# Eight filler products on TensorE, a new order of steps on every engine, and weight sums split between additions

**Profiler page.** The page is one execution under the profiler, slowest core; times in us unless marked ns, Lnnn a source line. Parts: engine busy times, 40 slices in busy tenths (PEclk is TensorE's granted clock), DMA queues, the critical chain, the costliest instruction groups (busy, mean ns, idle before and its releaser), DMA issues.

```text
span 171.5 us, 3142 instructions; the slowest of 8 cores (167.8 to 171.5 us)
## 1 busy us (share of the span) xinstructions
PE 147.1 (86%) x1158; PEld 109.6 (64%) x1158; DVE 127.9 (75%) x315; ACT 100.2 (58%) x178; POOL 50.6 (30%) x58
## 2 busy tenths in 40 slices
PE   0069999999563879999999999999997999999992
PEld 0047789995351467878766644444536999998871
DVE  6566999936996568995999673266889979999523
ACT  3123555976100027556548889999792687994740
POOL 4550000848998000232222000002730280403300
PEclk9999999999998589999999999999999999999999
DMA  5999436440000000000000000000000000000001
GB/s 123 234 283 334 162 131 161 139 122 2 0 4 0 0 0 0 0 0 4 11 0 0 4 2 15 0 4 0 2 4 2 0 4 0 2 0 4 0 0 61
DMA packets 3565, 7.79 MB, mean 45 GB/s; under 512 B 349, under 2 KB 2462, under 8 KB 3230
## 3 DMA queue, kind: packets, MB, share of 16 engines
q1 hardware_dynamic: 3550, 7.59, 15.0%
HBM read 6.49 MB, written 1.10 MB: 44 GB/s over the span
## 4 chain that ended last, share of the span: by engine, by line
PE 54%; POOL 15%; DVE 14%; ACT 7%; issue 5%; DMA 2%; DVEq 0%; POOLq 0%; ACTq 0%
PE ps L498 13%; PE ps L390 5%; ACT probs L747 5%; PE ps L394 5%; PE ps L391 4%; PE ps L514 4%; POOL sp L869 3%; PE ps L564 3%; PE ps L555 3%; POOL z L850 2%; POOL w1g L835 2%; PE ps L616 2%; POOL fr L835 2%; DMA x_in_sb<-in_x 2%; DVE inv L1193 2%
## 5 line engine op out<-in xcount | busy, mean ns | idle before, releaser
L1019 DVE TENSOR_REDUCE smax<-ps 128x2 f32<-128x1024 f32 x32 | 37.2, 1219 | 6.0 <-PE ps L514 5.8
L498 PEld LDWEIGHTS ps<-w_sb,hid 128*128 128x128 f32 x256 | 30.3, 192 | 3.1 <-DVE smax L1019 1.0
L747 ACT ACTIVATE probs<-ps 128x1024 f32<-128x1024 f32 x32 | 30.6, 1034 | 2.8 <-PE ps L555 2.5
L498 PE MATMUL ps<-w_sb,hid 128*128 128x128 f32 x256 | 31.4, 277 | 0.7 <-DVE smax L1019 0.7
L850 POOL TENSOR_TENSOR z<-z,part_y 128x512 f32<-128x512 f32 x12 | 16.1, 1342 | 52.8 <-ACT part_y L721 52.2
L706 ACT ACTIVATE hid<-ps 128x512 f32<-128x512 f32 x32 | 19.1, 601 | 15.8 <-PE ps L394 14.7
L721 ACT ACTIVATE part_y<-ps,cw 128x128 f32<-128x128 f32 x48 | 13.7, 372 | 9.1 <-PE ps L498 6.4
L564 PE MATMUL ps<-probs,v_aug 128*32 128x256 f32 x256 | 16.8, 385 | 0.3 <-ACT probs L747 0.3
L390 PE MATMUL ps<-x_hi,w_hi 128*128 128x512 f32 x32 | 15.2, 476 | 0.0
L394 PE MATMUL ps<-x_lo,w_hi 128*128 128x512 f32 x32 | 13.5, 423 | 0.0
L391 PE MATMUL ps<-x_hi,w_lo 128*128 128x512 f32 x32 | 13.5, 421 | 0.0
(11 more groups left out here) (234 smaller groups left out, 289.1 us busy)
## 6 DMA issues: line engine op xcount, KB each, us to landing
w_sb<-in_w SPq DMA_DIRECT2D x1, 1024.0 KB, 12.4
c_second<-in_second SPq DMA_DIRECT2D x1, 836.0 KB
probs<-in_w SPq DMA_DIRECT2D x1, 768.0 KB, 9.8
probs<-in_v SPq DMA_DIRECT2D x1, 512.0 KB, 13.9
v_sb<-in_v SPq DMA_DIRECT2D x1, 512.0 KB, 14.8
c_third<-in_third SPq DMA_DIRECT2D x1, 390.0 KB, 6.6
scr_q<-work SPq DMA_DIRECT2D x1, 384.0 KB, 3.0
scr_k<-work SPq DMA_DIRECT2D x1, 384.0 KB, 3.8
```

Source lines behind the costliest of these rows:

```text
L498: i = e.matmul(bank[:, t * P:(t + 1) * P], hid[:, m % RING, t * P:(t + 1) * P], w2_sb[:, m, :], start=c == 0, stop=c == 1)
L747: a(probs[:, v % PROBS].rearrange("p (u c) n -> p u (c n)", u=2), pair_of("s", v), ACT.Exp, scale=float(HD) ** -0.5).then_inc(w.p_ok, 1)
L1019: e.tensor_reduce(smax[:, t, j:j + HJ + 1:HJ], pair_of("unit", n), AX.X, ALU.max).then_inc(w.max_ok, 1)
```

**Timings so far.**

| | before |
|---|---|
| time, median of 3 (us) | 173.63 (173.09 to 174.01) |
| profiled execution: time, span of the slowest core (us) | 173.33, 171.5 |
| busy PE / DVE / ACT / POOL (us) | 147.1 / 127.9 / 100.2 / 50.6 |
| PE busy in 0:8, 12:36, 44:54 us | 0, 24.00, 4.55 |
| DVE busy in 36:40, 52:62, 64:96 us | 0, 4.74, 28.35 |
| mean granted TensorE clock | 0.978 |

**Computes.**

```python
x = L0_attn_q                                # (8, 512, 128)
xn = layernorm(x)
s = attention(xn)                            # 16 heads of 8: Q, K, V, softmax(QK/sqrt(8)) V, W_out
z = xn
for _ in range(2):                           # the two expert loops
    x_ = rmsnorm(z) * norm_w
    combine = two_level_router(x_)           # top 2 of 4 groups, top 1 of 2 in each
    h = silu(einsum('td,efd->tef', x_, w1))  # 8 experts, 256 hidden
    z = z + einsum('td,te->td', einsum('tef,edf->ted', h, w2), combine)
x = x + s * silu(z)
xn = layernorm(x)
# second layer: phase memory (sigmoid gates, cumulative sums, sin/cos), layernorm over
# 512 features with ln_g and ln_b, GELU MLP (W1, b1, W2, b2): s
# routed experts, sigmoid router, top 2 of 8, squared ReLU: g
x = x + s * silu(g)
```

**Change tried.** Five products of kind `warm` (ones times ones, 128x512, nobody reads them) go into TensorE's list, four ahead of `zT` and one ahead of `rows`; they wait for one memset, which VectorE now does first. Three of kind `tick` do the same between `unit` steps, with waits that are met early on. POOL runs `fold.0` after `add.0.3` and `fold.1` after `add.0.5`. All lists and bank numbers are new; the parts named in the next sections are kept here.

```diff
 PE_ORDER = """
-    zT@7 xs.0@3 qk.0@4 lg.0@0 u.0.0@6 u.0.1@7 u.0.2@3 u.0.3@1 qk.1@0 u.0.4@3 u.0.5@7 y.0.0@1 u.0.6@4
-    u.0.7@5 y.0.1@7 u.0.8@3 u.0.9@5 y.0.2@6 u.0.10@2 u.0.11@0 y.0.3@4 u.0.12@7 u.0.13@3 y.0.4@6 y.0.5@4 unit.0@0
-    unit.1@6 u.0.14@5 u.0.15@3 unit.2@0 unit.3@4 unit.4@2 unit.5@6 unit.6@0 unit.7@4 y.0.6@2 y.0.7@3 unit.8@4 rows@6
-    unit.9@6 unit.10@2 v@1 unit.11@4 xs.1@0 lg.1@7 u.1.0@1 u.1.1@6 u.1.2@0 u.1.3@2 u.1.4@4 u.1.5@5 unit.12@6
-    unit.13@2 y.1.0@0 y.1.1@4 unit.14@6 unit.15@0 u.1.6@5 u.1.7@2 u.1.8@4 u.1.9@5 unit.16@2 unit.17@0 unit.18@6
...
-    pv.12@3 pv.13 s.16@6 s.17@4 pv.14 pv.15 s.18@0 back.2 back.3 cols@4 s.19@6 s.20@0 on.0@2 pv.16@3 pv.17 pv.18
...
+    warm.0@5 warm.1@6 warm.2@6 warm.3@6 zT@4 xs.0@3 qk.0@1 lg.0@5 qk.1@7 u.0.0@3 u.0.1@4 u.0.2@0 u.0.3@1 u.0.4@6
+    u.0.5@4 y.0.0@6 u.0.6@3 u.0.7@5 y.0.1@7 u.0.8@5 u.0.9@3 y.0.2@2 u.0.10@1 u.0.11@4 y.0.3@3 u.0.12@7 u.0.13@0
+    y.0.4@5 u.0.14@4 u.0.15@0 y.0.5@2 unit.0@4 unit.1@0 unit.2@6 tick.0@3 unit.3@4 y.0.6@3 unit.4@0 tick.1@2
+    unit.5@4 y.0.7@2 unit.6@0 tick.2@7 unit.7@6 unit.8@2 warm.4@1 rows@0 v@5 xs.1@0 unit.9@6 unit.10@4 lg.1@1
+    u.1.0@2 u.1.1@0 u.1.2@3 u.1.3@2 u.1.4@4 u.1.5@1 y.1.0@0 u.1.6@1 unit.11@4 unit.12@6 y.1.1@2 unit.13@4 unit.14@0
+    unit.15@6 u.1.7@3 y.1.2@2 u.1.8@4 unit.16@6 u.1.9@0 mpt.0@1 unit.17@2 unit.18@4 unit.19@6 y.1.3@0 y.1.4@3
+    unit.20@4 unit.21@0 u.1.10@6 u.1.11@2 u.1.12@4 unit.22@6 unit.23@2 u.1.13@5 u.1.14@0 unit.24@6 unit.25@4
+    unit.26@0 u.1.15@2 y.1.5@3 unit.27@4 unit.28@6 s.0@0 y.1.6@2 s.1@4 s.2@6 y.1.7@3 unit.29@4 s.3@6 s.4@0 pv.0@2
+    pv.1 s.5@6 unit.30@4 pv.2 s.6@0 pv.3 pv.4@3 unit.31@4 s.7@0 s.8@6 pv.5 pv.6 pv.7 s.9@4 s.10@6 mpt.1@1 back.0
...
+    pv.21 pv.22 pv.23 yT.0@3 s.25@4 back.4 mag.0@3 lg1.0@6 s.26@4 s.27@0 s.28@2 back.5 pv.24@6 pv.25 s.29@0 s.30@4
...
 """

 DVE_ORDER = """
-    w1lo.0 split0.0 route_a.0 w1lo.1 cut.0 cut.1 route_b.0 v_lo trig max.0 max.1 max.2 max.3 max.4 max.5 max.6 max.7
-    share.0.6 share.0.7 ssq max.8 zs max.9 v split0.1 max.10 max.11 route_a.1 route_b.1 max.12 max.13 max.14 max.15
...
+    w1lo.0 split0.0 cut.0 w1lo.1 cut.1 route_a.0 route_b.0 trig max.0 max.1 max.2 max.3 max.4 max.5 share.0.6
+    share.0.7 max.6 ssq max.7 zs v max.8 split0.1 max.9 max.10 route_a.1 route_b.1 max.11 max.12 max.13 max.14
+    max.15 neg.0 max.16 mpt.0 max.17 max.18 max.19 v_lo max.20 max.21 max.22 max.23 max.24 max.25 max.26 max.27
...
 """

 POOL_ORDER = """
-    v_aug add.0.0 add.0.1 add.0.2 add.0.3 add.0.4 add.0.5 fold.0 fold.1 rms add.1.0 add.1.1 add.1.2 add.1.3 add.1.4
-    add.1.5 scale.0 c0.0 c1.0 sigmoid.0 scale.1 c0.1 sigmoid.1 rot.0 c1.1 rot.1 var.0 var.1
+    v_aug add.0.0 add.0.1 add.0.2 add.0.3 fold.0 add.0.4 add.0.5 fold.1 rms add.1.0 add.1.1 add.1.2 add.1.3 add.1.4
+    add.1.5 scale.0 c0.0 c1.0 sigmoid.0 scale.1 c0.1 c1.1 sigmoid.1 rot.0 rot.1 var.0 var.1
 """
...
                 if kind == "warm":
-                    e.matmul(bank, ones[:, :], ones_row[:, :], start=True, stop=True)
+                    e.wait_ge(w.set_row, 1)
+                    e.matmul(bank, ones_row[:, 0:P], ones_row[:, :], start=True, stop=True)
+                if kind == "tick":
+                    e.wait_ge((w.stats0_ok, w.rstd0_ok, w.z0_ok)[at[0]], 1)
+                    e.matmul(bank, ones_row[:, 0:P], ones_row[:, :], start=True, stop=True)
...
+            e.memset(ones_row[:, :], 1.0).then_inc(w.set_row, 1)
             for tile, value in ((minus_half, -0.5), (half_pi, float(np.pi / 2)), (tiny, 1e-8),
-                                (euler, float(np.e)), (mean_col, 1.0 / (CTX * P)), (ones, 1.0), (ones_row, 1.0)):
+                                (euler, float(np.e)), (mean_col, 1.0 / (CTX * P)), (ones, 1.0)):
                 i = e.memset(tile[:, :], value)
```

More of the change, by code:

```diff
@@ L86 @@
[L86 to L90, removed]
@@ L91 @@
-    mlp.0 mlp.1
+    warm.0@5 warm.1@6 warm.2@6 warm.3@6 zT@4 xs.0@3 qk.0@1 lg.0@5 qk.1@7 u.0.0@3 u.0.1@4 u.0.2@0 u.0.3@1 u.0.4@6
[3 more added lines that the diff above has]
+    u.1.0@2 u.1.1@0 u.1.2@3 u.1.3@2 u.1.4@4 u.1.5@1 y.1.0@0 u.1.6@1 unit.11@4 unit.12@6 y.1.1@2 unit.13@4 unit.14@0
@@ new lines @@
+    unit.15@6 u.1.7@3 y.1.2@2 u.1.8@4 unit.16@6 u.1.9@0 mpt.0@1 unit.17@2 unit.18@4 unit.19@6 y.1.3@0 y.1.4@3
+    unit.20@4 unit.21@0 u.1.10@6 u.1.11@2 u.1.12@4 unit.22@6 unit.23@2 u.1.13@5 u.1.14@0 unit.24@6 unit.25@4
+    unit.26@0 u.1.15@2 y.1.5@3 unit.27@4 unit.28@6 s.0@0 y.1.6@2 s.1@4 s.2@6 y.1.7@3 unit.29@4 s.3@6 s.4@0 pv.0@2
+    pv.1 s.5@6 unit.30@4 pv.2 s.6@0 pv.3 pv.4@3 unit.31@4 s.7@0 s.8@6 pv.5 pv.6 pv.7 s.9@4 s.10@6 mpt.1@1 back.0
+    back.1 s.11@0 s.12@4 pv.8@2 pv.9 pv.10 s.13@6 s.14@0 s.15@4 pv.11 pv.12@3 pv.13 s.16@6 pv.14 pv.15 s.17@4 s.18@0
@@ new lines @@
+    s.19@6 back.2 back.3 cols@4 pv.16@2 pv.17 s.20@0 on.0@3 s.21@4 s.22@6 pv.18 att.0@3 s.23@0 s.24@4 pv.19 pv.20@7
+    pv.21 pv.22 pv.23 yT.0@3 s.25@4 back.4 mag.0@3 lg1.0@6 s.26@4 s.27@0 s.28@2 back.5 pv.24@6 pv.25 s.29@0 s.30@4
+    pv.26 s.31@2 pv.27 pv.28@7 pv.29 pv.30 pv.31 q.0@5 back.6 back.7 f.0.0@3 on.1@4 f.0.1@1 att.1@2 bc.0.0@0
+    bc.0.1@4 bc.0.2@6 bc.0.3@3 yT.1@2 f.0.2@5 lg1.1@7 q.1@2 f.0.3@4 mag.1@6 y2.0.0@3 f.1.0@4 f.1.1@1 f.1.2@2 y2.0.1
+    y2.0.2 y2.0.3 bc.1.0@6 bc.1.1@5 bc.1.2@0 bc.1.3@6 f.1.3@7 hida.0@4 y2.1.0@2 y2.1.1 y2.1.2 hidb.0 st.0@6 hida.1@0
@@ L92 @@
+    st.1@6 hidb.1 y2.1.3 gT.0@3 mlpa.0@4 mlpa.1@5 gT.1@7 mlp.0 mlp.1
 """
 ACT_ORDER = """
[L95 to L103, removed]
+    w1hi.0 nT xT.0 w1hi.1 silu.0.0 silu.0.1 silu.0.2 silu.0.3 silu.0.4 silu.0.5 v_hi tanh.0 silu.0.6 silu.0.7 wy.0.0
@@ new lines @@
+    silu.0.8 wy.0.1 silu.0.9 wy.0.2 silu.0.10 silu.0.11 wy.0.3 silu.0.12 silu.0.13 silu.0.14 silu.0.15 wy.0.4 sin
+    wy.0.5 rows xT.1 silu.1.0 silu.1.1 silu.1.2 silu.1.3 tanh.1 silu.1.4 silu.1.5 silu.1.6 wy.1.0 wy.1.1 silu.1.7
+    wy.1.2 silu.1.8 silu.1.9 wy.1.3 wy.1.4 silu.1.10 silu.1.11 silu.1.12 silu.1.13 silu.1.14 silu.1.15 wy.1.5 exp.0
+    exp.1 exp.2 exp.3 exp.4 exp.5 exp.6 gate.0 exp.7 exp.8 exp.9 exp.10 exp.11 exp.12 exp.13 exp.14 exp.15 exp.16
+    exp.17 exp.18 exp.19 exp.20 hT.0 exp.21 exp.22 exp.23 exp.24 yT.0 exp.25 tg.0 exp.26 exp.27 exp.28 exp.29 exp.30
@@ L104 @@
+    exp.31 root.0 sqrt.0 hT.1 bc.0.0 bc.0.1 bc.0.2 bc.0.3 yT.1 square.0.0 square.0.1 tg.1 sqrt.1 square.0.2
+    square.0.3 root.1 turns.0 bc.1.0 bc.1.1 bc.1.2 square.1.0 bc.1.3 square.1.1 square.1.2 turns.1 square.1.3
+    squares.0 mix.0 squares.1 gelu.0 mix.1 gelu.1 gT.0 gT.1
 """
 DVE_ORDER = """
-    w1lo.0 split0.0 route_a.0 w1lo.1 cut.0 cut.1 route_b.0 v_lo trig max.0 max.1 max.2 max.3 max.4 max.5 max.6 max.7
-    share.0.6 share.0.7 ssq max.8 zs max.9 v split0.1 max.10 max.11 route_a.1 route_b.1 max.12 max.13 max.14 max.15
@@ L109 @@
[L109 to L113, removed]
@@ L114 @@
-    mix.0 ga.0 var.1 ga.1 mix.1 out.0 out.1
+    w1lo.0 split0.0 cut.0 w1lo.1 cut.1 route_a.0 route_b.0 trig max.0 max.1 max.2 max.3 max.4 max.5 share.0.6
+    share.0.7 max.6 ssq max.7 zs v max.8 split0.1 max.9 max.10 route_a.1 route_b.1 max.11 max.12 max.13 max.14
+    max.15 neg.0 max.16 mpt.0 max.17 max.18 max.19 v_lo max.20 max.21 max.22 max.23 max.24 max.25 max.26 max.27
+    max.28 share.1.6 share.1.7 max.29 max.30 o.0 max.31 neg.1 gate.0 o.1 mpt.1 norm.0 norm.1 o.2 o.3 norm.2 norm.3
+    w1g x1.0 yn.0 o.4 o.5 norm.4 sg.0 wgt.0 wc.0 norm.5 acc.0 scan.0 rank.0 cw2.0 o.6 o.7 split.0 norm.6 norm.7
@@ L115 @@
+    phase.0 residue.0 x1.1 gain.0.0 gain.0.1 yn.1 recip.0 sg.1 gain.0.2 split.1 gain.0.3 acc.1 phase.1 rank.1 cw2.1
+    wgt.1 residue.1 wc.1 gain.1.0 gain.1.1 gain.1.2 rot_a.0 rot_b.0 gain.1.3 mem.0 scan.1 recip.1 rot_a.1 rot_b.1
+    mem.1 var.0 mix.0 ga.0 var.1 ga.1 mix.1 out.0 out.1
 """
 POOL_ORDER = """
-    v_aug add.0.0 add.0.1 add.0.2 add.0.3 add.0.4 add.0.5 fold.0 fold.1 rms add.1.0 add.1.1 add.1.2 add.1.3 add.1.4
-    add.1.5 scale.0 c0.0 c1.0 sigmoid.0 scale.1 c0.1 sigmoid.1 rot.0 c1.1 rot.1 var.0 var.1
+    v_aug add.0.0 add.0.1 add.0.2 add.0.3 fold.0 add.0.4 add.0.5 fold.1 rms add.1.0 add.1.1 add.1.2 add.1.3 add.1.4
@@ L284, in build @@
         names = (
-            "set_up k_ones q_zero v_ones v_zero w1_set w1_split v1_set v1_split turn_in turn_set summed "
+            "set_row set_up k_ones q_zero v_ones v_zero w1_set w1_split v1_set v1_split turn_in turn_set summed "
             "cols_ps rows_ps rows_set w1g_set ident_set stats0_ok rstd0_ok rmsq_ok rms_ok z0_ok zs0_ok zT_ps "
```

**Effect.** Run time went down by 3.2%.

The changed kernel takes 168.14 us (median of 4, 167.57 to 168.97) against 173.82 us before: ratio 0.9682, 95% interval 0.9626 to 0.9738. The profiled execution took 167.57 us; its slowest core has a span of 165.8 us, before 171.5 us. Where a kernel of the experiments has only one or two undisturbed executions, those are given singly, since in its others one die was over 1% longer at a lower clock.

A forecast was written before the change was run, and what follows sets the result against it. Bounds up to 96 us: cold TensorE and POOL's folds. Transposes 9 us earlier, keys' second pass near 89 us instead of 95.8, nothing from the tail: about 7 us off, giving 166.5 us, range 162 to 171.

The forecast's parts named there:

- the slow TensorE: Up to 96 us: a cold TensorE was claimed to run at 1.2 GHz until about 20.4 us.
- POOL's folds: Both folds run after the last addition, 42.07 to 54.2 us; row sums, RMS step and second transposes were claimed to wait.
- Some 4 us off the first expert loop: Fillers double the rate by 11.2 us: projection saves 0.85 us, logits about 0.5, twelve expert products about 0.2 each.
- Row sums near 48 us, transposes near 51: Behind the last addition only about 6 us of fold stay; second transposes start 9 us earlier, rows to units running fast.
- 2 later with 4 gained ahead of it: With fold.0 between additions, add.0.4 comes perhaps 2 us later, against 4 us gained in the first expert loop.
- VectorE's maxima then need 38 us: After second transposes: 23 units at 1.22 us of VectorE, 28 us, plus 10 or so; keys' second pass near 89 us.
- Nothing for the tail: The tail of 75 us keeps its softmax and router chains; its new order was given no gain.

**Why the prediction was nearly right, and which steps of it failed.**

Forecast were 166.5 us, in a range of 162 to 171; measured 168.14 us, 5.7 us faster (ratio 0.9682) where 7 were expected. The two causes were named rightly, the slow TensorE and POOL's folds; of the sizes two were wrong, in opposite directions, so that the number is closer than its steps.

**The main cause.** TensorE is kept at work between 40 and 56 us, and so keeps its full rate when the second expert loop begins. Before, its slowest core waited 4.25 us for POOL's folds and then worked at a granted clock of 0.50 (1.2 GHz, where 1.00 is 2.4) from about 55 to 61.5 us, and every core fell somewhere between 45 and 64 us; after, all eight cores of the profiled execution show 1.00 from 22 to 80 us. It takes the split folds and the late fillers (the three between the score units and the one ahead of the row sums) together, and neither was enough by itself. With both folds put back behind the last addition, the rest of the change kept, the kernel took 176.2 us (one execution), slower than before: a wait of 3.9 us, and 0.50 until past 66 us. Without the four late fillers it took 171.0 and 169.1 us, without all eight 171.7 us, and six and all eight of the cores fell to 0.50 between 48 and 64 us, although no single wait there was longer than 1.8 us. Without the late four, the three cores that were at 0.50 for some 10 us had spans of 168.6 to 169.3 us, and the one that never fell 162.9 us, no more than such cores of the changed kernel (163.4 and 163.5). So what the late fillers bring is the rate. One end is open: in the slowest of the changed kernel's four executions two cores show a mean granted clock of 0.969, below every core of the profiled one (0.979 at least), and no trace shows when they fell.

**The new order is a condition, not an ornament.** Fillers alone in the old order gave 171.2 us (ratio 0.988), the split alone a ratio of 0.989, both together in the old order 171.2 us (0.989): the parts do not add up there. The traces show one reason. With both in the old order the first score products wait 1.4 to 3.1 us on every core for the stacked keys, the keys' pieces as they come back from memory; in the kernel before six cores waited, 0.4 to 2.0 us. The new order makes the key product ahead of the first hidden unit, writes its pieces out at 20.4 us instead of 24.0 (slowest cores), and puts the first scores after all hidden units; one core still waits, 0.4 us. Cores of like clock show what the order adds: those at 0.50 from about 12 to 19 us and not again had spans of 167.2 to 168.3 us with both parts in the old order, and 165.8 us in the new one. That the wait for the keys alone makes the difference was not tried, nor which other moves of the new order count.

**"Some 4 us off the first expert loop", by four fillers at the start: right in kind, too large on every core.** The fillers did raise the rate: the first transposes took 0.63 us instead of 1.09, the query product 0.94 instead of 1.71. But on the slowest core they end at 7.2 us, the array then stands idle for 1.29 and 2.03 us around one short step, and on six of the eight cores the rate falls again between 10 and 14 us. Two cores of the same execution after the change, same list, 12 to 14 us (length, PE, PEld, DVE, ACT, POOL, granted clock), the slowest and the fastest:

```profile
12.00:14.00 2.00, 2.00 (x9) 1.46 (x8) 1.44 (x3) 1.96 (x2) 0.00 (x0) 0.61 0.97 305
...
12.00:14.00 2.00, 2.00 (x13) 1.29 (x11) 1.51 (x3) 1.78 (x2) 0.00 (x0) 1.00 0.88 290
```

The Trainium skill, "TensorE: Matmul & The Clock Gate", Part 1 (the HAM clock gate), says that half rate is the default which activity lifts, and that the monitor runs free and does not restart with the kernel, so that the point of change varies; the two rows agree, since equal lists met it at different points.

The first expert output began at 21.9 us on the slowest core and 19.5 us on the fastest; before, at 23.0 on the slowest and 20.4 on the fastest, whose expert products ran at the fast rate from 15 us without any filler. Like with like, that is 1.1 and 0.9 us, not 4. The two cores that kept the rate show a second reason: there TensorE waits 0.6 us for VectorE's second split of the expert weights, until 17.84 us (core 5). The forecast took the loop as bound by TensorE, and a faster TensorE meets VectorE there.

**"Row sums near 48 us, transposes near 51": late on the slowest core.** They came at 51.4 and 53.5 us (49.0 and 51.1 on the fastest core). The fold behind the last addition measured 6.04 us, as forecast, but the addition between the folds came 3.0 us later than before (41.87 against 38.87 us), not 2 later with 4 gained ahead of it. Those terms would have put the end of the fold at 46 us, not the row sums at 48; it came at 50.57. Nor was it the fold that the row sums then stood behind. On the chain are VectorE's last two expert additions and a maximum, up to 50.34 us, and then the last filler itself, 1.12 us: a filler ahead of work that is ready delays it, here by 0.8 us at most (50.57 to 51.35). The transposes gained 6.5 us, not 9. The stretch from the row sums to the transposes took 2.1 us instead of 5.8, a gain of 3.7 where about 3 were forecast, with three score units moved out of it as well as the faster rate.

**"VectorE's maxima then need 38 us", from the transposes to the second pass over the keys: this step failed.** From the transposes to the first exponential it took 33.4 us, before 33.05. Summing all remaining maxima was wrong: the first exponentials come before the last maxima of the other half, and between 64 and 88 us TensorE is busy 23.85 us of 24, VectorE 23.11. The start before was misread as well: the second pass began with a score product at 90.98 us and its first exponential at 93.1, not at 95.8. The forecast thus took 2.2 us off the transposes' 9 for this stage, where it took 0.4 off 6.5. By luck the two errors nearly cancelled: 6.2 us gained at that point, where 6.8 had been summed.

**"Nothing for the tail": right within half a microsecond.** From the first exponential to the end it is 78.4 us before, 78.9 after.

How much is rate and how much is waiting can be estimated from cores that show a mean granted clock of 1.00. Before, three such cores had spans of 165.2, 165.9 and 166.3 us; after, three of four had 163.0 to 163.5 and one 165.3. So such a core gains some 2.5 us, and the rest of the 5.7 us is, by this estimate, that the slowest core no longer pays for a fall in the middle of the kernel. The 2.5 us are not waiting alone, since a mean of 1.00 hides the slow start. With all eight fillers left out of the changed kernel five such cores had 165.9 to 166.5 us, no less than before; with only the four late ones out three had 162.9 to 163.6; with all fillers and the split in the old order two had 164.7 and 165.0. So these microseconds come with the four fillers at the start, and in full only in the new order.

**What to carry to other kernels.**

Look at what follows a wait of TensorE as well as at the wait: 4 us for POOL's folds were followed by nearly 7 us at half rate, and putting the folds back cost 8 us where the wait was 3.9. Place fillers among the real work: those that ended at 7.2 us, with 1.3 and 2.0 us of idle still to come, lost the rate on six of eight cores, while with those between 40 and 52 us it held on all eight of the profiled execution. Look for what they delay as well, here the row sums by 0.8 us at most. Try the parts in the old order too: here they were worth some 2 us each and 1.9 us together, and 5.7 only with the order that had been built around them.

**What the runs showed of the hardware that was not expected.**

With the same list, the cores of one execution lose the rate at different times or not at all: after the change two of eight never fell, six did between 10 and 14 us; before, spans ran from 167.8 to 171.5 us. The waits alone do not tell which: a core with 0.5 and 2.0 us of idle fell (core 1), one with 0.8 and 2.0 us did not (core 5). The slowest core after was the one whose fall lasted longest, to about 19 us, where the others were back at 1.00 by 16. And the granted clock reads 1.00 from the start of a trace, while 512-column products still take 0.43 us: before the first fall of a trace the step between equal products has to be read, not the column.
